# Layer 0's quantised feed-forward in four stages of one projection each, with one buffer in place

### What does this kernel compute?

```python
def act_qdq(x):                       # 16-bit scale from the maximum over all of x
    scale = jnp.maximum(jnp.max(jnp.abs(x)) / qmax, 1e-12)
    return jnp.clip(jnp.round(x / scale), -qmax - 1.0, qmax) * scale
...
x = act_qdq(x)                                   # (32*256, 256)
up = act_qdq(x @ lpbq_dequant(w_up).T)           # (32*256, 768)
gate = act_qdq(x @ lpbq_dequant(w_gate).T)
sig = fixed_qdq_u16(jax.nn.sigmoid(gate))
gate = act_qdq(gate * sig)
o = act_qdq(gate * up)
return o @ lpbq_dequant(w_down).T
```

### What does the change do?

The work is cut in units of 128x1024 (two column blocks of one chunk, 48 in all). Four stages remain: q4a projects gate alone and takes two maxima of it (of its absolute value and of its value); q4b projects up for its maximum alone, and forms the product; q4c projects up again, forms the output and takes its maximum; q4d projects down. x is transposed once: the transposed parts overwrite X in on-chip memory, X itself goes to memory in q4a and comes back in q4d. Gate, product and output share one float32 home per unit, in place: units of odd chunks stay in `uq`, those of even chunks go through memory in a ring. The product's maximum comes from the fused minus-product maximum (the most positive value of a product of gate and sigmoid from the largest gate alone). The scales are worked out inside the next stage. The values' means move from q4a to q4d.

```diff
+def streamed(c):
+    return c % 2 == 0
+def unit_home(k, ring, t):
+    c, at = t // HQ4, stream_index(t)
+    return ring[at % len(ring)][:, :] if streamed(c) else cols(k.UQ, at * 2 * UW, 2 * UW).bitcast(F32)
+def project_unit(nc, out, w, x, u):
+    for b in range(2):
+        j = 2 * u + b
+        terms = [(w[a], x, part, h) for h in range(DH) for a, part in ((0, 0), (0, 1), (1, 0))]
+        for at, (weights, xp, part, h) in enumerate(terms):
+            mm = nc.tensor.matmul(out[:, b * TB:(b + 1) * TB], weights[:, h * H0 + j * P:h * H0 + (j + 1) * P],
+                                  xp[:, (part * DH + h) * TB:(part * DH + h + 1) * TB], start=at == 0, stop=at == len(terms) - 1)
...
 q4a, VectorE:
+                    for u in range(HQ4):
+                        t = c * HQ4 + u
+                        if u == 1 and c + 1 < NT:
                             split(c + 1)
                         dve.wait_ge(g_copied, t + 1)
+                        g = unit_home(k, ring, t)
+                        v.tensor_reduce(cols(k.gmax, t, 1), g, AX.X, ALU.max, apply_absolute_value=True).then_inc(g_max, 1)
+                        v.tensor_reduce(cols(k.gtop, t, 1), g, AX.X, ALU.max).then_inc(g_max, 1)
...
 q4b, VectorE:
+                for t in range(LAST):
+                    sigmoid_integers(t)
+                    if t + AHEAD < LAST:
+                        up_max(t + AHEAD)
+                    product(t)
+                    # product(t):
+                    v.tensor_tensor_reduce(unit_home(k, ring, t), gq[t % 2][:, :], sq[t % 2][:, :], -1.0, 0.0, ALU.mult, ALU.max,
+                                           accum_out=cols(k.pmax, t, 1)).then_inc(prod_ready, 1)
 q4b, ScalarE:
+                    sigmoid(t)
+                    if t + 1 < LAST:
+                        integers(t + 1)
 q4b, the queue:
+                for t in range(LAST):
+                    if streamed(t // HQ4):
+                        if stream_index(t) + RING - 1 < STREAM:
+                            load(stream_index(t) + RING - 1)
+                        store(t)
...
 q4c, ScalarE, then VectorE:
+                    nc.scalar.activation(pq[t % 2][:, :], unit_home(k, ring, t), ACT.Identity, scale=k.col("prod_mult")).then_inc(pq_ready, 1)
+                    act.wait_ge(u_done, t + 1)
+                    nc.scalar.activation(uq[t % 2][:, :], ps_u[t % BANKS][:, :], ACT.Identity, scale=k.col("up_mult")).then_inc(uq_ready, 1)
+                    v.tensor_tensor(unit_home(k, ring, t), pq[t % 2][:, :], uq[t % 2][:, :], ALU.mult).then_inc(o_ready, 1)
+                    v.tensor_reduce(cols(k.omax, t, 1), unit_home(k, ring, t), AX.X, ALU.max, apply_absolute_value=True).then_inc(o_max, 1)
...
 q4d, the queue:
+                for at in range(RING):
+                    load(at)
+                load_x(0)
+                load_x(1)
+                for s in range(2):
+                    sp.dma_start(ctx[s][:, :], k.ctxN[s]).then_inc(ctx_loaded[s], 16)
+                for c in range(NT):
+                    if c + 2 < NT:
+                        load_x(c + 2)
+                    for s in range(c * SEQ, (c + 1) * SEQ):
+                        sp.wait_ge(centred, 2 * (s + 1))
+                        sp.dma_start(k.valD[s], vp[s % 2][:, :]).then_inc(v_stored[s % 2], 16)
+                        if s + 2 < k.NB:
+                            sp.dma_start(ctx[s % 2][:, :], k.ctxN[s + 2]).then_inc(ctx_loaded[s % 2], 16)
+                    for at in range(RING + c // 2 * HQ4, RING + (c // 2 + 1) * HQ4):
+                        if streamed(c) and at < STREAM:
+                            load(at)
 q4d, VectorE:
+                for c in range(NT + 2):
+                    if c < NT:
+                        low(c * HQ4)
+                        value_means(c * SEQ)
+                        low(c * HQ4 + 1)
+                        value_mean_unit(c * SEQ)
+                        value_means(c * SEQ + 1)
+                        low(c * HQ4 + 2)
+                        value_mean_unit(c * SEQ + 1)
+                    if 0 <= c - 2:
+                        statistics(c - 2)
+                    if 0 <= c - 1 < NT:
+                        residual(c - 1)
...
 layer0:
-            phase_q4_inner(k, "q4b", wT, True)
-        phase_q4_o_max(k, "q4c")
-        phase_q4_down(k, "q4d", wdT, 4)
+                phase_q4_gate(k, wT[0])
+            phase_q4_product(k, wuT)
+            phase_q4_output(k, wuT)
+        phase_q4_down(k, wdT, 4)
```

More of the change, by code:

```diff
@@ L849, in _, with stream_index, finish_scale, x_space @@
                 nc.gpsimd.partition_all_reduce(every[:, :], part[:, :], P, bass.bass_isa.ReduceOp.max).then_inc(every_ready, 1)
-def phase_q4_inner(k, name, wT, second):
+HQ4, UW = 3, 2 * TB
+def streamed(c):
+    return c % 2 == 0
+def stream_index(t):
+    return t // (2 * HQ4) * HQ4 + t % HQ4
+def unit_home(k, ring, t):
+    c, at = t // HQ4, stream_index(t)
+    return ring[at % len(ring)][:, :] if streamed(c) else cols(k.UQ, at * 2 * UW, 2 * UW).bitcast(F32)
+def finish_scale(dve, v, step, done, e, job):
+    _, _, qmax, floor, factor, scale, mult = job
+    if factor is not None:
+        v.tensor_scalar(e, e, factor, None, ALU.mult).then_inc(step, 1)
+        done += 1
+        dve.wait_ge(step, done)
+    v.tensor_scalar(scale, e, 1.0 / qmax, floor, ALU.mult, ALU.max).then_inc(step, 1)
+    done += 1
+    dve.wait_ge(step, done)
+    v.reciprocal(mult, scale).then_inc(step, 1)
+    done += 1
+    if factor is not None:
+        dve.wait_ge(step, done)
+        v.tensor_scalar(mult, mult, factor, None, ALU.mult).then_inc(step, 1)
+        done += 1
+    return done
+def project_unit(nc, out, w, x, u):
[5 more added lines that the diff above has]
+                                  xp[:, (part * DH + h) * TB:(part * DH + h + 1) * TB], start=at == 0, stop=at == len(terms) - 1)
+    return mm
+def x_space(k, c):
+    return cols(k.X, c * TB // P * D, TB // P * D)
+def phase_q4_gate(k, wg):
     nc = k.nc
@@ L868, in phase_q4_inner @@
         xn = [ph.sb("xn_high", [P, CT * D], F16), xq[:, :].bitcast(F16)]
-        xT = [[ph.sb(f"xT{i}_{part}", [P, DH * TB], F16) for part in ("high", "low")] for i in range(2)]
+        xT = [x_space(k, c).bitcast(F16) for c in range(NT)]
+        ring = [ph.sb(f"gate{i}", [P, UW]) for i in range(RING)]
         ps_x = [ph.ps(f"ps_x_{part}", [P, DH * TB], F16) for part in ("high", "low")]
-        ps_u = [ph.ps(f"ps_u{i}", [P, TB]) for i in range(BANKS)]
-        unit_ready, xq_ready, xh_ready, xl_ready, turned, xT_ready = (
-            ph.sem(n) for n in ("unit_ready", "xq_ready", "x_high_ready", "x_low_ready", "x_turned", "xT_ready"))
@@ L874, in phase_q4_inner @@
[L874 to L900, removed]
@@ new lines, in phase_q4_gate, with _, store_x @@
+        half = lambda t, i: t[:, i * DH * TB:(i + 1) * DH * TB]
+        with nc.Block() as block:
+            @block.sync
+            def _(sp):
+                def store_x(c):
+                    sp.dma_start(k.xD[c], x_space(k, c)).then_inc(x_stored[c % 4], 16)
+                for c in range(4):
+                    store_x(c)
+                for c in range(NT):
+                    if c + 4 < NT:
+                        sp.wait_ge(g_copied, c * HQ4 + 1)
+                        store_x(c + 4)
+                    if streamed(c):
+                        for t in range(c * HQ4, (c + 1) * HQ4):
+                            sp.wait_ge(g_copied, t + 1)
+                            at = stream_index(t)
+                            sp.dma_start(k.unitD[at], ring[at % RING][:, :]).then_inc(g_stored[at % RING], 16)
+                for i in range(RING):
+                    sp.wait_ge(g_stored[i], 16 * (LAST // 2 // RING))
@@ L925, in _ @@
                     pe.wait_ge(xT_ready, 2 * (c + 1))
[L926 to L933, removed]
+                    for u in range(HQ4):
+                        t = c * HQ4 + u
+                        wait(pe, g_copied, t + 1 - BANKS)
+                        project_unit(nc, ps_g[t % BANKS], wg, xT[c], u).then_inc(g_done, 1)
+                        if u == 1 and c + 1 < NT:
                             turn(c + 1)
@@ L939, in columns @@
                     act.wait_ge(turned, 2 * n + i + 1)
-                    wait(act, u_done, (n - 1) * HC)
-                    nc.scalar.activation(xT[n % 2][i][:, :], ps_x[i][:, :], ACT.Copy).then_inc(xT_ready, 1)
+                    if i == 0:
+                        act.wait_ge(x_stored[n % 4], 16 * (n // 4 + 1))
+                    nc.scalar.activation(half(xT[n], i), ps_x[i][:, :], ACT.Copy).then_inc(xT_ready, 1)
                 def keep(t):
                     act.wait_ge(g_done, t + 1)
[L945 to L958, removed]
+                    at = stream_index(t)
+                    if streamed(t // HQ4) and at >= RING:
+                        act.wait_ge(g_stored[at % RING], 16 * (at // RING))
```

(118 more changed lines are left out.)

454 lines of the change are left out of this document (206 added, 248 removed).

### What does the profiler show before the change?

The page is one execution under the profiler, slowest core; times in us unless marked ns, Lnnn a source line. Parts: engine busy times, 40 slices in busy tenths (PEclk is TensorE's granted clock), DMA queues, the critical chain, the costliest instruction groups (busy, mean ns, idle before and its releaser), DMA issues. The chain is left out here.

```text
span 1965.5 us, 29227 instructions; the slowest of 8 cores (1941.9 to 1965.5 us)
## 1 busy us (share of the span) xinstructions
PE 1455.9 (74%) x10044; PEld 990.4 (50%) x10058; DVE 1429.4 (73%) x2833; ACT 987.1 (50%) x1663; POOL 379.4 (19%) x430
## 2 busy tenths in 40 slices
PE   0599996899996877710399665999385589955698
PEld 0488885444443333300388443787232367834555
DVE  7599997566664999968699864888595576466653
ACT  0566664444442888868677353444253343244321
POOL 3344551111111000000000202777200300001000
PEclk9999998899998888865699897999697788667889
DMA  7222120344443788878565574676240000000000
GB/s 219 84 65 65 66 71 18 115 164 159 163 160 122 219 245 247 244 224 279 198 202 177 170 238 131 194 199 186 71 136 1 22 12 13 1 1 17 6 1 22
DMA packets 144595, 242.01 MB, mean 123 GB/s; under 512 B 16832, under 2 KB 79296, under 8 KB 143424
## 3 DMA queue, kind: packets, MB, share of 16 engines
q1 hardware_dynamic: 144448, 240.14, 39.2%
HBM read 162.43 MB, written 77.59 MB: 122 GB/s over the span
## 5 line engine op out<-in xcount | busy, mean ns | idle before, releaser
L1258 PE MATMUL q4d_ps_d<-wdT_high,q4d_o_high 128*128 128x256 f16 x384 | 105.8, 275 | 120.8 <-DVE q4d_oq L1220 120.8
L1051 DVE TENSOR_REDUCE gmax<-uq 128x1 f32<-128x512 f32 x96 | 65.8, 686 | 102.5 <-ACT uq L947 102.5
L947 ACT ACTIVATE uq<-q4a_ps_g 128x512 f32<-128x512 f32 x96 | 57.4, 598 | 131.6 <-PE q4a_ps_g L919 131.6
L919 PE MATMUL q4b_ps_u<-q4b_xT_high,wuT_high 128*128 128x512 f16 x192 | 81.5, 425 | 40.4 <-ACT q4b_xT_low L941 40.4
L1258 PE MATMUL q4d_ps_d<-wdT_high,q4d_oq 128*128 128x256 f16 x384 | 105.6, 275 | 0.0
L1258 PE MATMUL q4d_ps_d<-wdT_low,q4d_o_high 128*128 128x256 f16 x384 | 105.6, 275 | 0.0
L1258 PEld LDWEIGHTS q4d_ps_d<-wdT_high,q4d_o_high 128*128 128x128 f16 x384 | 37.8, 99 | 129.6 <-DVE q4d_oq L1220 125.1
L951 ACT ACTIVATE q4b_gate<-q4b_gq,q_columns 128x512 f32<-128x512 int16 x96 | 69.4, 723 | 26.5 <-DVE q4b_gq L1010 26.5
L1113 POOL TENSOR_TENSOR q4a_vp<-q4a_ctx,q4a_vmean 128x256 f32<-128x256 f32 x64 | 37.9, 614 | 230.3 <-DVE q4a_vmean L999 222.8
L919 PE MATMUL q4b_ps_u<-q4b_xT_low,wuT_high 128*128 128x512 f16 x192 | 81.3, 424 | 0.0
L919 PE MATMUL q4b_ps_u<-q4b_xT_high,wuT_low 128*128 128x512 f16 x192 | 80.6, 420 | 0.0
(11 more groups left out here) (592 smaller groups left out, 4753.5 us busy)
## 6 DMA issues: line engine op xcount, KB each, us to landing
gate<-uq SPq DMA_DIRECT2D x96, 256.0 KB, 2.3
q4b_gate<-gate SPq DMA_DIRECT2D x96, 256.0 KB, 3.7
prod<-q4b_prod SPq DMA_DIRECT2D x96, 256.0 KB
q4c_raw<-prod SPq DMA_DIRECT2D x32, 768.0 KB, 5.9
q4d_raw<-prod SPq DMA_DIRECT2D x32, 768.0 KB, 5.3
values<-q4a_vp SPq DMA_DIRECT2D x32, 260.0 KB
mlstm_va<-values SPq DMA_DIRECT2D x32, 260.0 KB, 3.3
X<-in_x SPq DMA_DIRECT2D x4, 2048.0 KB, 21.0
```

Source lines behind the costliest of these rows:

```text
L919: mm = nc.tensor.matmul(out[:, :], part[:, h * H0 + j * P:h * H0 + (j + 1) * P], xp[:, h * TB:(h + 1) * TB], start=at == 0, stop=at == len ...
L947: nc.scalar.activation(g[t % RING][:, :], ps_g[t % BANKS][:, :], ACT.Copy).then_inc(g_copied, 1)
L1051: v.tensor_reduce(cols(k.gmax, t, 1), g[t % RING][:, :], AX.X, ALU.max, apply_absolute_value=True).then_inc(g_max, 1)
L1258: mm = nc.tensor.matmul(ps_d[s % BANKS][:, j * D:(j + 1) * D], parts[s % RING][o][:, h * S + j * P:h * S + (j + 1) * P], wT[w][:, h * D:(h ...
```

### What were the times without the change?

| what | before |
|---|---|
| median of 3 runs | 1972.43 us (1954.48 to 1992.33) |
| the profiled execution's own time | 1967.19 us |
| its span on the slowest core (8 cores: 1941.9 to 1965.5) | 1965.5 us |
| PE, DVE, ACT, POOL busy | 1455.9, 1429.4, 987.1, 379.4 us |
| memory traffic of the core | 242.01 MB, mean 123 GB/s |
| stages q4a to q4d in the span | from about 360 to 1,099 us |

### What was expected?

The prediction took TensorE to bound gate and output, per-unit instructions the product stage, and one queue's transfers the down stage. Its terms, -113 - 59 + 32 + 27 = -113 us, gave 1,862 us, range 1,832 to 1,912.

### Faster or slower?

Change in run time: -3.8%.

The changed kernel took 1903.57 us (median of 6 runs, 1885.73 to 1987.60), the kernel before 1982.38 us in the 6 runs it now has (1954.48 to 2090.55). The ratio is 0.9617, 95% interval 0.957 to 0.9664, so the change made the kernel 3.8% faster, about 75 us. Runs in which cores ran at a lower TensorE clock than the kernel's fastest runs show are left out of every comparison here, so a median over all runs can lie above what its ratio says.

A forecast was written before the change was run, and what follows sets the result against it.

The forecast's parts named there:

- The product stage: Second stage, q4b: 3.2 us x 48 = 153 us of instructions, with scales 165 against 224 us before, 59 less.
- The output stage: Third stage, q4c: TensorE-bound at 124 us, with scales 135 against 103 us before, 32 more.
- The gate stage: First stage, q4a: about 143 us of TensorE, 152 with start-up, against some 265 us before, 113 less.
- The down stage: Last stage, q4d: one queue's loads about 135 us, with context stalls and late start 175 against 148, 27 more.
- The feared lower clock under denser matmuls: Whole kernel: serialising transfers and a lower clock cost 100 us, giving 1,960; chances within 2% 0.07, slower 0.03.

The follow-up runs named there:

- run 1: The changed kernel with the odd chunk's context loads and value stores issued before the wait for the even chunk's matmuls and the next three units: ratio 0.9483.

### Why the kernel became faster, and by less than forecast

The four stages are named by what they make: gate, product, output, down (q4a to q4d in the diff). Their lengths are taken on core 2 unless said otherwise, between GpSimd's reductions of the maxima (the marks).

**The main cause.** The kernel is faster because one projection's matmuls left a stage that was nothing but matmuls for a stage that had none. Both kernels run 1,728 projection matmuls in the first three stages. In the old first stage TensorE was busy 250.0 of 250 us on core 2, and with five sixths of one of its two projections left out there, 480 matmuls, the stage fell by 103.2 us and the core's span by 103.3. In the new output stage, where VectorE has 113 us of work and some 19 us of waits whatever TensorE does, leaving out as many matmuls took off 4.9 us (136.0 to 131.1 us, core 0). So the same matmuls cost 103 us in the old place and some 5 in the new. The Trainium skill, in "Perfetto Trace Analysis", Optimization Strategy, says that where the most contended engine changes over time, performance may improve "by interleaving those regimes in addition to optimizing within each regime". The trace agrees: a stage with TensorE busy all of 250 us and one without a matmul became parts of three stages with 124 us of projection matmuls each.

**The product stage: right in kind, larger than forecast** (70.3 us less against 59). It was VectorE-bound, 196.8 of 206 us busy, and is so now with 139.9 of 150. The second transposing of x is 19.6 us of the saving, measured by leaving out 15 of its 16 chunks in the kernel before. The rest is VectorE's list, in the sums of its records: the conversion of the gate (46.1 us) went to ScalarE, product and maximum in two instructions (130.5 us) became one fused instruction (58.2 us), the conversion of the sigmoid fell from 40.5 to 32.8 us, and the maximum of up (58.3 us) came in. That this list makes the rest is read from the traces; no run separates its items. The forecast had added up the durations of one unit's instructions, 3.2 us x 48 = 153 us. They do add up to that (1,215, 685, 1,211 and 79 ns), but neighbours overlap: VectorE was busy 139.9 us with them and the scales, and the stage took 150.8 us instead of 165.

**The output stage: the right size, with a reason that does not hold alone** (34.2 us more against 32). The forecast called it TensorE-bound at 124 us, but with a sixth of the matmuls it still took 131 us. There VectorE's 111 us of work and 18.6 us in which it waits for ScalarE fill it, and ScalarE waits for streamed units. That these came out near 124 us of matmuls and 11 for the start was luck.

**The gate stage: the step that failed first** (89.9 us less against 113). The forecast took 143 us of TensorE as the limit over VectorE's 117 us of maxima and the split, and with the start 152. It overlooked the order: the split of the next chunk stood behind the copy and two maxima of the current one, and the next transposes behind the split. A chunk took 10.80 or 12.49 us instead of 8.66, since TensorE waited 1.97 us for each split and ran at a granted clock of 0.58 for 4 us behind some of these waits. With the quantising and the split moved ahead, and nothing left out, the stage took 154.2 us instead of 193.5. The 152 was the price of another order than the one in the diff. The forecast also counted this stage before as some 265 us where it was 283.4 from mark to mark, so 18 of the 41.5 us by which it missed the new length do not show in the difference.

**The down stage: the mechanism was right, its size was not.** The forecast had the context loads (of the value work, which moved here) behind units and x, 4 us of stall in every second chunk and a late start, 27 us more in all; measured were 56.4 more. Two chunks took 24 us instead of 15.7, so the stall was 8, and the first matmul came 18.1 us after the mark instead of 13.4. Two things were missed. The queue's engine stands at the wait for an even chunk's matmuls while the next context could be loaded; with the context issued first, the stage lost 20 us. And with five places in the ring the third unit of an even chunk can be loaded only when the previous even chunk is projected: ScalarE waited 45.1 us for units in 7 waits, and 55.4 us with the context issued first (core 0). With the value work back in the gate stage the down stage took 154.4 us, 50 less, for 10 more in gate and product together. Of the Trainium skill, "DMA: Bandwidth & Descriptors", Queues, rings and completion order, states that each DMA engine takes descriptors of a ring in order. That fits: the context load waited 9.4 us from issue to use behind three units and a block of x.

**The sum.** Forecast 113 us less and 1,862 us; measured about 75 less, a ratio of 0.9617, which from 1972.43 is 1,897 us. That lies in the range of 1,832 to 1,912, but two terms of four were off by 23 and 29 us, both in the same direction, and a third by 11 in the other. So the number lies 35 us above the forecast and inside only for the width of the range; the mechanism of the gain was right, the length of the gate and the down stage was not. The feared lower clock under denser matmuls did not come: 0.92 to 0.96 in the first three stages. Where it fell, TensorE had stood still: 0.58 behind a wait for the split, 0.50 in the 18 us before the first matmul of the down stage, 0.83 in that stage as a whole.

**Open.** With the value work back in the gate stage the first matmul of the down stage came 13.3 us after the mark, so 5 us of its late start belong to that work; the other 13 and the ring's depth were not tried. Of the 50 us, 20 come back with another order of the same loads; how much of the rest is the 17 MB themselves is not shown.

### What carries over to other kernels?

Price work by the stage in which it stands: a pass of matmuls that costs its full length where TensorE is always busy may be nearly free beside work that another engine must do anyway. The largest busy time of a stage is a bound and not its length: follow one whole round through the in-order engines, and ask what each instruction stands behind. A queue that first waits for a buffer blocks every load issued after it, however early that one could go; issue first what is free first (20 us here), and count the ring's places against the order in which they are released, which the waits here suggest and no run tried.

### What was not expected of the hardware?

- Leaving out 480 matmuls of the output stage did not make the kernel faster: 1909.99 us in one run, against 1885.73 to 1891.56 of the changed kernel with all of them. The mean granted clock of its cores was 0.857 to 0.875 there, against 0.899 to 0.910. Most of that is the stage itself: TensorE was busy 48 of 130 us in it, at a clock of 0.51 instead of 0.97, which by estimate takes 0.03 off a mean over some 1,880 us (0.46 x 130 / 1,880). The core with 0.875 took 1873.0 us, within the 1866.4 to 1889.8 us of the changed kernel's cores. What made other cores longer, up to 1908.3 us, is not shown.
- By the traces, widening VectorE's instructions gives little by itself. A maximum over 1,024 float32 columns took 1,215 ns and one over 512 686 ns, but neighbours overlap: in VectorE's timeline of the changed kernel the next one starts 1.13 us after a wide one (430.80 to 431.93), and 0.60 us after a narrow one (868.86 to 869.46). From start to start 48 wide ones would so save about 3 us against 96 narrow ones, an estimate from these distances (54.2 against 57.6 us).
